# Moving the stream of gathered expert rows by one slot in a two-layer decoder kernel

## The chip, the cores and the metric

The kernel runs on one core of one Trainium2 chip. A core has five engines that run their own instruction lists and wait for each other on semaphores: TensorE (PE, matrix products; its weight loads are shown apart as PEld), VectorE (DVE), ScalarE (ACT), GpSimd (POOL) and SyncE (SP, which only starts transfers). The metric is the device time of one execution in microseconds (us), lower is better. Three runs of the kernel before gave 3475.12, 3476.87 and 3482.71 us; the median, 3476.87 us, is the time to compare with.

## What is computed

Eight sequences (elements) of 256 tokens by 256 features pass through a decoder in float32. The part that the change touches is the third of the five first sublayers, a mixture in which each token picks rows of a table:

```python
x = x + _L0_attn_ref(_layernorm(x), ...)              # a
x = x + _L0_xattn_ref(_layernorm(x), ctx, ctx, ...)   # b
x = x + _L0_ffn_ref(_layernorm(x), ...)               # c
x = x + _L1_attn_ref(_layernorm(x), ...)              # d
x = x + _L1_xattn_ref(_layernorm(x), ctx, mask, ...)  # e
x = x + _L1_ffn_ref(_layernorm(x), ...)               # six local layers

def _L0_ffn_ref(hidden_states, Wq, keys, down_embed, up_embed, Wg, Wu, Wd):   # c
    ...                                    # scores; top 8 by top 8; top 8 of the pairs, 4 heads
    down = down_embed[indices]             # 32 rows for each token
    up = up_embed[indices]
    w = jnp.einsum('btd,bthkd->bthk', hidden_states, down)
    w = jax.nn.silu(w) * jax.nn.softmax(scores, axis=-1)
    experts_states = jnp.einsum('bthk,bthkd->btd', w, up)
    mlp = jax.nn.silu(hidden_states @ Wg.T) * (hidden_states @ Wu.T) @ Wd.T
    return mlp + experts_states
```

## The kernel before

`first_layers` does the five sublayers a to e for the eight elements; `local_layers` then does the six local layers. Each engine's work in `first_layers` is a list of small pieces, written out by hand in the tables `ORDER["tensor"]`, `["scalar"]`, `["vector"]`, `["gpsimd"]` and `["sync"]`. A piece is named by its sublayer, what it does and its element: `c_dot5.1` is sublayer c, half group 5, element 1. An engine runs its list strictly in this order, and each piece waits on semaphores for what it needs. The lists are software pipelined: while sublayer c works on element n, a and b already work on later elements and d and e on element n-1.

**The stream.** The 32 rows of a token come in for 256 tokens as 64 gathers of 128 rows, four gathers to a half group, 16 half groups (0 to 15) to an element. POOL starts them (line 511, `c_gather`*j*), into a ring of four half groups (`RH = 4`): half group j may be started when the PE has used half group j-4 (`rows_used`). Then for each half group DVE forms four dot products (`c_dot`, line 1269), ACT a tanh (`c_tanh`), DVE four coefficients (`c_coef`, lines 1281 and 1282), ACT four diagonal matrices (`c_diag`, line 964), and PE adds the weighted rows into an accumulator (`c_up`, line 743). When all 16 are in, ACT copies the accumulator (`c_fold`, line 974), PE folds it (`c_fold`, line 753), and DVE adds it to x (`c_add`, line 1118). That x is what sublayer d of the same element starts from (`d_stats`).

**The other chain through the same engines.** The gathers of element n can only start when its row numbers are ready (`c_pick1`, the cast at line 1253, semaphore `routed`). These come from sublayer c's norm, which comes from sublayer b's end: DVE `b_spread` (line 1189), POOL `b_root` (a power, line 503), DVE `b_bias` (line 1194), ACT `b_apply`, DVE `b_add` and `c_stats` (line 1102), POOL `c_rstd` (line 498), then ACT, PE and DVE up to `c_pick1`. POOL does the six such roots of a phase between its gathers. Here the **phase of element n** is the time from its row numbers (`c_pick1.n`) to those of element n+1. In the phase of element n the list of DVE runs in turn through the last dots of element n-1, `c_dot0` of element n, `c_add` of element n-1, sublayers d and e of n-1, the end of b for n+1, and the routing of n+1.

Of the kernel before, what the change touches and what calls it, by code (L numbers as in the profile page):

```python
# [42 lines left out]
def first_layers(nc, xall, x_loaded, ident, ident_bf, shared, dram):  # L43
# [31 lines left out]
        c_up4.3 e_v.2 e_hT.2 b_h1.4 e_w.2 b_h0.4 e_q.2 c_up5.3 e_sa.2 c_up6.3 c_y1.3 c_up7.3 e_pT.2 e_o.2 c_up8.3 a_hT.6 c_hT.4 e_y.2 e_cT.3 e_u.2
        c_q0.4 c_q1.4 c_up9.3 c_sa.4 b_cT.5 a_k.6 c_sb.4 c_up10.3 a_q.6 b_hT.5 e_k.3 a_v.6 c_up11.3 a_z.6 c_m0.4 c_m1.4 c_m2.4 c_m3.4 c_up12.3
        c_up13.3 b_g.5 c_m4.4 c_m5.4 c_up14.3 c_m6.4 c_up15.3 c_m7.4 c_fold.3 a_o.6 c_y0.4 c_up0.4 d_hT.3 c_up1.4 d_k.3 d_q.3 a_y.6 d_v.3 d_s.3 b_gt.5
        c_up2.4 b_m0.5 d_pT.3 b_m1.5 d_o.3 b_qa.5 b_qb.5 c_up3.4 b_m2.5 b_m3.5 c_up4.4 e_v.3 e_hT.3 b_h1.5 e_w.3 b_h0.5 e_q.3 c_up5.4 e_sa.3 c_up6.4
# [4 lines left out]
        c_q1.6 c_up9.5 c_sa.6 b_cT.7 c_sb.6 c_up10.5 b_hT.7 e_k.5 c_up11.5 c_m0.6 c_m1.6 c_m2.6 c_m3.6 c_up12.5 c_up13.5 b_g.7 c_m4.6 c_m5.6 c_up14.5
        c_m6.6 c_up15.5 c_m7.6 c_fold.5 c_y0.6 c_up0.6 d_hT.5 c_up1.6 d_k.5 d_q.5 d_v.5 d_s.5 b_gt.7 c_up2.6 b_m0.7 d_pT.5 b_m1.7 d_o.5 b_qa.7 b_qb.7
        c_up3.6 b_m2.7 b_m3.7 c_up4.6 e_v.5 e_hT.5 b_h1.7 e_w.5 b_h0.7 e_q.5 c_up5.6 e_sa.5 c_up6.6 c_y1.6 c_up7.6 e_pT.5 e_o.5 c_up8.6 c_hT.7 e_y.5
        e_cT.6 e_u.5 c_q0.7 c_q1.7 c_up9.6 c_sa.7 c_sb.7 c_up10.6 e_k.6 c_up11.6 c_m0.7 c_m1.7 c_m2.7 c_m3.7 c_up12.6 c_up13.6 c_m4.7 c_m5.7 c_up14.6
# [2275 lines left out]
```

## Time and profile before

| | us |
|---|---|
| median of three runs | 3476.87 |
| the profiled execution, its own time | 3483.59 |
| its span in the trace | 3481.7 |
| time outside the span | 1.9 |
| PE busy (94% of the span) | 3287.7 |
| DVE busy (77%) | 2690.0 |
| POOL busy (65%) | 2249.9 |
| ACT busy (61%) | 2114.0 |

The profiled execution is 6.7 us above the median. The shares are averages over two very different parts, so they do not say what bounds the part that is changed: the chain of waits, the waits of an engine by cause, and the timelines of one phase do. In a timeline row the number in square brackets is the idle time of that engine just before the instruction, with what ended it. Rows of one element's phase stand for all of them where the text says so.

### The profile page before, as it was taken

To read this page: it belongs to the slowest core of one execution; us is meant where nothing else is said; L and a number is where in the kernel's file an instruction comes from. 1 tells how busy PE (TensorE), PEld (TensorE's weight loads), DVE (VectorE), ACT (ScalarE), POOL (GpSimd) and SP (SyncE) were. 2 spreads that over 40 slices of the span, in tenths; PEclk is the share of its full clock that TensorE was granted. 3 is DMA by queue.
4 is the path that set the end of the run, shared out by engine and by line. 5 is a ranking of instruction groups with operands and counts; after the bars stand their busy time and mean duration, and the time that the engine had idled before them with its cause. 6 is when DMAs were issued, how large, how long until landed. Compare 5 with 4: busy or idle time off the path is not lost.

```text
span 3481.7 us, 102040 instructions
## 1 busy us (share of the span) xinstructions
PE 3287.7 (94%) x38106; PEld 2270.1 (65%) x38106; DVE 2690.0 (77%) x8770; ACT 2114.0 (61%) x6700; POOL 2249.9 (65%) x2083
## 2 busy tenths in 40 slices
PE   8899999886789999999999999999999999999998
PEld 6566766563446666666666666666666666666667
DVE  3688878774498888888887878888888788888873
ACT  4455555453266666666666766666766666666663
POOL 1677777676387667667666667667667667667650
PEclk9799999897899999999999999999999999999999
...
GB/s 139 163 189 189 186 179 181 179 186 223 59 188 157 141 180 162 169 162 156 174 163 159 153 157 183 153 183 138 148 195 162 162 157 153 171 182 163 142 151 67
DMA packets 460045, 565.96 MB, mean 163 GB/s; under 512 B 51456, under 2 KB 396320, under 8 KB 458016
## 3 DMA queue, kind: packets, MB, share of 16 engines
...
q14 instruction: 190, 1.56, 0.2%
...
## 4 chain that ended last, share of the span: by engine, by line
PE 69%; issue 2%; DVE 2%; POOL 0%; DMA 0%; ACT 0%; SPq 0%; DVEq 0%; POOLq 0%; ACTq 0%
PE pj L1875 28%; PE pj L1948 13%; PE y_ps L1931 9%; PE y_ps L1957 7%; PE o_ps L1906 6%; PE sc L1891 4%; PE tp L1853 1%; DVE l_probs L2159 0%; DVE l_qk_sin L2119 0%; DVE l_qk_cos L2117 0%; DMA l_qkT<-parked_qk 0%; DVE l_ss L2110 0%; DMA l_qk_gain<-in_gains 0%; DVE l_qk_turned L2143 0%; DVE l_p_turned L2176 0%
## 5 line engine op out<-in xcount | busy, mean ns | idle before, releaser
L1875 PE MATMUL pj<-w_qkv,l_xT 128*128 128x512 f32 x2304 | 1084.9, 608 | 13.5 <-ACT l_qk_sq L1997 10.7
L1816 POOL TENSOR_TENSOR l_qk_rot<-l_qk_cos,l_qk_sin 128x512 f32<-128x512 f32 x376 | 547.4, 1456 | 626.6 <-DVE l_qk_sin L2119 626.1
L1875 PEld LDWEIGHTS pj<-w_qkv,l_xT 128*128 128x128 f32 x2304 | 419.7, 192 | 431.7 <-issue 396.7
L511 POOL DMA_INDIRECT f_rows<-in_emb,f_expert x512 | 505.6, 987 | 225.6 <-issue 142.4
L2006 ACT ACTIVATE l_probs<-l_probs,l_low 128x96 f32<-128x96 f32 x1536 | 553.2, 367 | 5.0 <-DVE l_low L2159 4.4
L2159 DVE CUSTOM_DVE_ANT_0 l_probs<-sc,l_shut,l_r_q 128x96 f32<-128x96 f32 x1536 | 385.0, 308 | 208.6 <-PE sc L1891 208.3
L1948 PE MATMUL pj<-l_xnT,l_w 128*128 128x256 f32 x2112 | 481.1, 380 | 2.8 <-issue 2.8
L1948 PEld LDWEIGHTS pj<-l_xnT,l_w 128*128 128x128 f32 x2112 | 402.9, 191 | 96.4 <-issue 23.2
L1821 POOL TENSOR_TENSOR l_r_q<-l_ssm,l_minus_half 128x8 f32<-128x8 f32 x188 | 337.9, 1797 | 15.7
L1931 PE MATMUL y_ps<-w_o,l_oT 128*128 128x256 f32 x1536 | 339.6, 379 | 1.8 <-ACT l_oT L1978 1.8
L2119 DVE TENSOR_TENSOR l_qk_sin<-l_qk_raw,l_rope 128x512 f32<-128x512 f32 x384 | 337.5, 879 | 0.0
L1821 POOL TENSOR_TENSOR l_r_k<-l_ssm,l_minus_half 128x8 f32<-128x8 f32 x188 | 325.4, 1731 | 15.7
L1978 ACT ACTIVATE l_qk_raw<-pj 128x512 f32<-128x512 f32 x384 | 226.7, 590 | 173.6 <-PE pj L1875 144.4
L1931 PEld LDWEIGHTS y_ps<-w_o,l_oT 128*128 128x128 f32 x1536 | 292.2, 190 | 60.9 <-issue 22.0
L1906 PE MATMUL o_ps<-l_pT,l_v 64*32 64x128 f32 (+1 forms) x12288 | 272.3, 270 | 35.4 <-issue 22.2
L1978 ACT ACTIVATE l_v<-pj 128x512 f32<-128x512 f32 x192 | 113.5, 592 | 311.6 <-PE pj L1875 304.9
L2006 ACT ACTIVATION_READ_ACCUMULATOR l_probs<-l_probs,l_low 128x1 f32 x1536 | 296.5, 193 | 0.0
L2033 ACT ACTIVATE l_gate<-pj,l_ff_cols 128x256 f32<-128x256 f32 (+1 forms) x282 | 132.4, 469 | 262.7 <-PE pj L1948 261.5
L2117 DVE TENSOR_TENSOR l_qk_cos<-l_qk_raw,l_rope 128x512 f32<-128x512 f32 x384 | 278.1, 724 | 0.0
L1906 PEld LDWEIGHTS o_ps<-l_pT,l_v 64*32 64x32 f32 x12288 | 173.3, 107 | 156.2 <-issue 136.2
L2110 DVE TENSOR_REDUCE l_ss<-l_qk_sq 128x8 f32<-128x512 f32 x384 | 256.3, 668 | 15.7 <-POOL l_r_q L1821 10.0
L1957 PE MATMUL y_ps<-l_w,l_hT 128*128 128x256 f32 x1128 | 254.2, 382 | 0.0
...
## 6 DMA issues: line engine op xcount, KB each, us to landing
...
f_rows<-in_emb,f_expert POOLq DMA_INDIRECT x512
...
```

The costliest lines, as they stand in the source:

```text
L511: pool.indirect_dma_start(rows[:, j % RH, k, :], None, dram["emb"], bass.IndirectOffsetOnAxis(ap=expert[:, n % 2, at:at + 1], axis=0)).the ...
L1816: pool.tensor_tensor(qk_rot[:, i % ROTS, :], qk_cos[:, b, :], qk_sin[:, b, :], ALU.add).then_inc(rotated if s == 0 else pool_front, 1)
L1821: pool.tensor_tensor(inv_norm, ssm[:, b, :], minus_half[:, :], ALU.pow).then_inc(pool_front, 1)
L1875: last = pe.matmul(pj[b][:, :], xT[:, k, t * P:(t + 1) * P], w_qkv[:, k, s * INNER + c * 512:s * INNER + (c + 1) * 512], start=(k == 0), s ...
L1906: last = pe.matmul(into[x * DH + d:x * DH + d + BLOCK, :, :], v[rows, par, b // 2, h * DH + d:h * DH + d + BLOCK], pT[rows, u % 2, b // 2, ...
L1931: last = pe.matmul(y_ps[:, t, :], oT[:, k, t * P:(t + 1) * P], w_o[:, k, :], start=(t == 0 and k == 0), stop=(t == TILES - 1 and k == HP - 1))
L1948: last = pe.matmul(pj[b][:, s * SEQ:(s + 1) * SEQ], w_1[:, k, at:at + P], xnT[:, k, :], start=(k == 0), stop=(k == KC - 1))
L1957: last = pe.matmul(y_ps[:, t, :], hT[:, f, t * P:(t + 1) * P], w_2[:, f, :], start=(f == 0), stop=(f == FC - 1))
L1978: return nc.scalar.activation(dst, src, ACT.Copy)
L2006: last = nc.scalar.activation(tile, tile, ACT.Exp, bias=low[:, u % 2, at, t:t + 1], scale=-1.0, accum_out=p_sum[:, u % 2, at, t:t + 1])
L2119: nc.vector.tensor_tensor(pairs, swapped_halves[:, :, ::-1, :], table(1, 0, DH).rearrange("p h (a d) -> p h a d", a=2), ALU.mult).then_inc ...
L2159: last = nc.vector.tensor_tensor_reduce(probs[:, u % 2, at, t * WIDE:(t + 1) * WIDE], sc[x][:, p, t, :], shut[:, t, :], r_q[:, par, t, h:h ...
```

## The change

The tables of all engines but SyncE are rewritten, and each `c_gather` piece of four gathers becomes two pieces of two, `c_ga` and `c_gb`, so that a root can stand between them. In the middle elements the pieces of the stream from half group 5 on (`c_dot`, `c_tanh`, `c_coef`, `c_diag`, `c_up`) stand one slot later among the other pieces, up to half group 15, which now stands where half group 0 of the next element stood alone. On POOL the roots from `e_rstd` to `f_rstd` stand one half group earlier among the gathers (`d_rstd`, behind half group 2, stays), and `c_rstd` half a half group earlier: between the two pairs of one half group. In the streams of elements 1 to 6 everything moves so; in element 0 only `c_rstd.1` does, and in element 7 nothing does. No instruction is added or taken away, and no tile changes.

```diff
     ORDER["vector"] = """
...
-        c_coef4.1 c_dot5.1 e_shift.0 b_qk0.2 b_qk1.2 b_qk2.2 b_qk3.2 c_coef5.1 e_hT.0 c_dot6.1 b_stats.3 c_coef6.1 ...
+        c_coef4.1 e_shift.0 b_qk0.2 b_qk1.2 b_qk2.2 b_qk3.2 e_hT.0 c_dot5.1 b_stats.3 c_coef5.1 b_h0.2 b_h1.2 c_dot6.1 ...
...
-            def gather(j):
+            def gather(j, two):
                 def rows_of(n):
-                    pool.wait_ge(routed, n + 1)
-                    wait(pool, rows_used, HALVES * n + j - RH + 1)
-                    for k in range(HALF):
+                    if two == 0:
+                        pool.wait_ge(routed, n + 1)
+                        wait(pool, rows_used, HALVES * n + j - RH + 1)
+                    for k in range(2 * two, 2 * two + 2):
                         at = j * HALF + k
                         pool.indirect_dma_start(rows[:, j % RH, k, :], None, dram["emb"],
                                                 bass.IndirectOffsetOnAxis(ap=expert[:, n % 2, at:at + 1], axis=0)).then_inc(gathered[j % RH], 16)
                 return rows_of
...
-            do.update({f"c_gather{j}": gather(j) for j in range(HALVES)})
+            do.update({f"c_ga{j}": gather(j, 0) for j in range(HALVES)})
+            do.update({f"c_gb{j}": gather(j, 1) for j in range(HALVES)})
```

On PE, at the end of the stream of element 2 (the start of the phase of element 3), the order before was this; the rows `facc<-f_rows,f_diag` are `c_up`, those with `w_qkv` and `f_hT_c` are `c_m4` to `c_m7`, and the one with `f_pairs` is `c_fold`:

```order
314 L715 MATMUL fp<-f_hT_c,w_qkv 128x256 x8
315 L743 MATMUL facc<-f_rows,f_diag 64x256 x8
316 L715 MATMUL fp<-f_hT_c,w_qkv 128x256 x4
317 L743 MATMUL facc<-f_rows,f_diag 64x256 x8
318 L715 MATMUL fp<-f_hT_c,w_qkv 128x256 x4
319 L753 MATMUL fp<-f_e_p,f_pairs 64x512 x2
320 L605 MATMUL fp<-f_v_ad,f_a_p 128x256 x2
321 L728 MATMUL facc<-w_qkv,f_mT 64x256 x16
```

and now it is this (line numbers are six higher in the changed kernel):

```order
313 L721 MATMUL fp<-f_hT_c,w_qkv 128x256 x8
314 L749 MATMUL facc<-f_rows,f_diag 64x256 x8
315 L721 MATMUL fp<-f_hT_c,w_qkv 128x256 x4
316 L749 MATMUL facc<-f_rows,f_diag 64x256 x8
317 L721 MATMUL fp<-f_hT_c,w_qkv 128x256 x4
318 L749 MATMUL facc<-f_rows,f_diag 64x256 x8
319 L759 MATMUL fp<-f_e_p,f_pairs 64x512 x2
320 L611 MATMUL fp<-f_v_ad,f_a_p 128x256 x2
321 L734 MATMUL facc<-w_qkv,f_mT 64x256 x16
```

The last two `c_up` moved back by one piece each: half group 15 stood ahead of `c_m7`, and stands now between `c_m7` and `c_fold`. On DVE the same shows as `c_m3 c_dot15 c_coef15 c_dot0 a_probs c_add`, where it was `c_dot15 c_m1 c_coef15 c_m2 c_weight b_g c_m3 c_dot0 a_probs c_add`.

On POOL, in the stream of element 4, from the root of sublayer e (`f_rstd_e`) to that of the next b (`f_rstd_b`), the order before was this; an x4 is one half group of gathers, and `f_b_rstd` is `b_root`:

```order
92 L498 TENSOR_TENSOR f_rstd_e<-f_var_eps_e,f_minus_half 128x2
93 L511 DMA f_rows<-in_emb,f_expert 128x512 x12
94 L503 TENSOR_TENSOR f_b_rstd<-f_b_var,f_minus_half 128x8
95 L511 DMA f_rows<-in_emb,f_expert 128x512 x4
96 L498 TENSOR_TENSOR f_rstd_c<-f_var_eps_c,f_minus_half 128x2
97 L511 DMA f_rows<-in_emb,f_expert 128x512 x4
98 L498 TENSOR_TENSOR f_rstd_b<-f_var_eps_b,f_minus_half 128x2
99 L511 DMA f_rows<-in_emb,f_expert 128x512 x16
```

and now:

```order
92 L502 TENSOR_TENSOR f_rstd_e<-f_var_eps_e,f_minus_half 128x2
93 L516 DMA f_rows<-in_emb,f_expert 128x512 x12
94 L507 TENSOR_TENSOR f_b_rstd<-f_b_var,f_minus_half 128x8
95 L516 DMA f_rows<-in_emb,f_expert 128x512 x6
96 L502 TENSOR_TENSOR f_rstd_c<-f_var_eps_c,f_minus_half 128x2
97 L516 DMA f_rows<-in_emb,f_expert 128x512 x2
98 L502 TENSOR_TENSOR f_rstd_b<-f_var_eps_b,f_minus_half 128x2
99 L516 DMA f_rows<-in_emb,f_expert 128x512 x16
```

Between `b_root` and `c_rstd` stood four gathers, and now stand six.

## Rows read from the trace of the kernel before

**Rows 1.** Chain of waits, in order of time, merged: start us, us, what (its earliest long piece)

```profile
916.02 5.95 DMA l_qk_gain<-in_gains
```

**Rows 2.** Who waited for whom, POOL, 97 to 872 us: total us, times, longest us

```profile
POOL f_rows L511 <- DVE f_expert L1253: 56.9, 8, 27.9
...
POOL f_rstd_c L498 <- DVE f_var_eps_c L1102: 10.6, 7, 2.8
...
POOL f_b_rstd L503 <- DVE f_b_var L1189: 3.4, 4, 2.1
```

**Rows 3.** Timeline of DVE, phase of element 3: start us, us, line, operation, [idle before]

```profile
383.27 0.19 DVE L1253 CAST f_expert<-f_expertf 128x64 uint32<-128x64 f32 x1
...
394.25 0.42 DVE L1269 CUSTOM_DVE_ANT_0 f_rows<-f_hc,f_rows 128x256 f32<-128x256 f32 x1 [0.26 <-DVE f_mT L1291]
...
396.41 0.69 DVE L1118 TENSOR_TENSOR x_all<-fp,x_all 128x512 f32<-128x512 f32 x1 [0.16 <-PE fp L753]
...
436.57 0.17 DVE L1189 TENSOR_SCALAR f_b_var<-f_b_squares 128x8 f32<-128x8 f32 x1 [0.38 <-ACT f_b_sq L1024]
...
439.87 0.42 DVE L1269 CUSTOM_DVE_ANT_0 f_rows<-f_hc,f_rows 128x256 f32<-128x256 f32 x1 [2.83 <-DMA f_rows<-in_emb,f_expert]
...
480.03 0.20 DVE L1253 CAST f_expert<-f_expertf 128x64 uint32<-128x64 f32 x1
```

**Rows 4.** Timeline of POOL, the same phase

```profile
383.75 1.02 POOL L511 DMA_INDIRECT f_rows<-in_emb,f_expert  x1 [3.72 <-DVE f_expert L1253]
...
398.78 0.76 POOL L498 TENSOR_TENSOR f_rstd_d<-f_var_eps_d,f_minus_half 128x2 f32<-128x2 f32 x1
...
430.85 0.95 POOL L511 DMA_INDIRECT f_rows<-in_emb,f_expert  x1 [0.30 <-PE facc L743]
...
437.35 1.68 POOL L503 TENSOR_TENSOR f_b_rstd<-f_b_var,f_minus_half 128x8 f32<-128x8 f32 x1
...
447.11 0.71 POOL L498 TENSOR_TENSOR f_rstd_c<-f_var_eps_c,f_minus_half 128x2 f32<-128x2 f32 x1 [2.81 <-DVE f_var_eps_c L1102]
...
480.52 1.02 POOL L511 DMA_INDIRECT f_rows<-in_emb,f_expert  x1 [3.71 <-DVE f_expert L1253]
```

**Rows 5.** Timeline of PE, the same phase

```profile
393.36 2.00 PE L715 MATMUL fp<-f_hT_c,w_qkv 128*128 128x256 f32 x8
...
395.29 1.08 PE L753 MATMUL fp<-f_e_p,f_pairs 128*64 128x512 f32 x4
...
424.88 0.60 PE L541 MATMUL fp<-identity,f_h_be 128*128 128x128 f32 x4
...
478.07 1.96 PE L743 MATMUL facc<-f_rows,f_diag 64*64 64x256 f32 x32
```

**Rows 6.** Stretch of that phase: us, busy of PE PEld DVE ACT POOL, PEclk, DMA

```profile
396.00:432.00 36.00, 36.00 (x313) 26.11 (x313) 30.81 (x129) 25.62 (x80) 27.27 (x29) 1.00 0.70 190
```

**Rows 7.** Timeline of DVE, ACT and PE, the last half group of element 7

```profile
868.65 0.42 DVE L1269 CUSTOM_DVE_ANT_0 f_rows<-f_hc,f_rows 128x256 f32<-128x256 f32 x1 [1.30 <-DMA f_rows<-in_emb,f_expert]
...
870.79 1.06 ACT L964 ACTIVATE f_diag<-f_pairs,f_coef 128x64 f32<-128x64 f32 x4 [0.43 <-DVE f_coef L1282]
...
874.21 1.09 PE L743 MATMUL facc<-f_rows,f_diag 64*64 64x256 f32 x16
...
877.85 0.69 DVE L1118 TENSOR_TENSOR x_all<-fp,x_all 128x512 f32<-128x512 f32 x1 [7.09 <-PE fp L753]
```

**Rows 8.** Timeline of DVE, phase of element 6

```profile
686.72 0.42 DVE L1269 CUSTOM_DVE_ANT_0 f_rows<-f_hc,f_rows 128x256 f32<-128x256 f32 x1 [0.26 <-DVE f_mT L1291]
...
691.77 0.69 DVE L1118 TENSOR_TENSOR x_all<-fp,x_all 128x512 f32<-128x512 f32 x1 [3.58 <-PE fp L753]
```

**Rows 9.** Who waited for whom, DVE, 195 to 772 us, columns as in rows 2

```profile
DVE f_rows L1269 <- DMA f_rows<-in_emb,f_expert: 25.9, 24, 2.8
```

**Rows 10.** A stretch after little matmul work, columns as in rows 6

```profile
442.00:446.00 4.00, 2.30 (x19) 1.93 (x20) 2.06 (x6) 3.67 (x12) 2.00 (x2) 0.50 1.03 183
```

**Rows 11.** Timeline of PE just behind that stretch

```profile
446.32 1.99 PE L743 MATMUL facc<-f_rows,f_diag 64*64 64x256 f32 x16
```

More of the change, by code:

```diff
@@ L75, in first_layers @@
[L75 to L78, printed above, removed]
@@ L83, in first_layers @@
[L83 to L86, printed above, removed]
@@ L169, in first_layers @@
[L169 to L172 removed]
+        c_coef4.1 e_shift.0 b_qk0.2 b_qk1.2 b_qk2.2 b_qk3.2 e_hT.0 c_dot5.1 b_stats.3 c_coef5.1 b_h0.2 b_h1.2 c_dot6.1 b_centre.2 e_s.0 e_low.0
@@ new lines, in first_layers @@
+        b_spread.2 c_coef6.1 c_dot7.1 b_bias.2 e_probs.0 c_coef7.1 b_add.2 c_stats.2 c_shift.2 c_dot8.1 c_dot9.1 c_coef8.1 e_u.0 c_coef9.1 b_shift.3
+        f_stats.0 c_dot10.1 c_s0.2 c_s1.2 c_coef10.1 c_s2.2 c_s3.2 c_dot11.1 c_pair.2 c_dot12.1 c_coef11.1 c_pick0.2 c_coef12.1 c_pick1.2 a_z.4
+        c_dot13.1 c_m0.2 c_coef13.1 c_dot14.1 c_m1.2 c_coef14.1 c_m2.2 c_weight.2 b_g.3 c_m3.2 c_dot15.1 c_coef15.1 c_dot0.2 a_probs.4 c_add.1
+        c_coef0.2 d_stats.1 c_dot1.2 d_shift.1 c_coef1.2 c_m4.2 c_m5.2 c_m6.2 c_m7.2 c_dot2.2 e_mask.1 b_scan.3 a_shift.5 c_coef2.2 c_dot3.2 d_top.1
@@ new lines, in first_layers @@
+        b_g.4 c_m3.3 c_dot15.2 c_coef15.2 c_dot0.3 a_probs.5 c_add.2 c_coef0.3 d_stats.2 c_dot1.3 d_shift.2 c_coef1.3 c_m4.3 c_m5.3 c_m6.3 c_m7.3
+        c_dot2.3 e_mask.2 b_scan.4 a_shift.6 c_coef2.3 c_dot3.3 d_top.2 a_stats.7 a_y.5 c_coef3.3 c_dot4.3 b_gt.4 d_inv.2 d_o.2 e_stats.2 c_coef4.3
+        e_shift.2 b_qk0.4 b_qk1.4 b_qk2.4 b_qk3.4 e_hT.2 c_dot5.3 b_stats.5 c_coef5.3 b_h0.4 b_h1.4 c_dot6.3 b_centre.4 e_s.2 e_low.2 b_spread.4
+        c_coef6.3 c_dot7.3 b_bias.4 e_probs.2 c_coef7.3 b_add.4 c_stats.4 c_shift.4 c_dot8.3 c_dot9.3 c_coef8.3 e_u.2 c_coef9.3 b_shift.5 f_stats.2
@@ new lines, in first_layers @@
+        c_dot6.4 b_centre.5 e_s.3 e_low.3 b_spread.5 c_coef6.4 c_dot7.4 b_bias.5 e_probs.3 c_coef7.4 b_add.5 c_stats.5 c_shift.5 c_dot8.4 c_dot9.4
+        c_coef8.4 e_u.3 c_coef9.4 b_shift.6 f_stats.3 c_dot10.4 c_s0.5 c_s1.5 c_coef10.4 c_s2.5 c_s3.5 c_dot11.4 c_pair.5 c_dot12.4 c_coef11.4
+        c_pick0.5 c_coef12.4 c_pick1.5 a_z.7 c_dot13.4 c_m0.5 c_coef13.4 c_dot14.4 c_m1.5 c_coef14.4 c_m2.5 c_weight.5 b_g.6 c_m3.5 c_dot15.4
+        c_coef15.4 c_dot0.5 a_probs.7 c_add.4 c_coef0.5 d_stats.4 c_dot1.5 d_shift.4 c_coef1.5 c_m4.5 c_m5.5 c_m6.5 c_m7.5 c_dot2.5 e_mask.4 b_scan.6
@@ new lines, in first_layers @@
+        c_weight.6 b_g.7 c_m3.6 c_dot15.5 c_coef15.5 c_dot0.6 c_add.5 c_coef0.6 d_stats.5 c_dot1.6 d_shift.5 c_coef1.6 c_m4.6 c_m5.6 c_m6.6 c_m7.6
+        c_dot2.6 e_mask.5 b_scan.7 c_coef2.6 c_dot3.6 d_top.5 c_coef3.6 c_dot4.6 b_gt.7 d_inv.5 d_o.5 e_stats.5 c_coef4.6 e_shift.5 b_qk0.7 b_qk1.7
+        b_qk2.7 b_qk3.7 e_hT.5 c_dot5.6 c_coef5.6 b_h0.7 b_h1.7 c_dot6.6 b_centre.7 e_s.5 e_low.5 b_spread.7 c_coef6.6 c_dot7.6 b_bias.7 e_probs.5
+        c_coef7.6 b_add.7 c_stats.7 c_shift.7 c_dot8.6 c_dot9.6 c_coef8.6 e_u.5 c_coef9.6 f_stats.5 c_dot10.6 c_s0.7 c_s1.7 c_coef10.6 c_s2.7 c_s3.7
```

161 lines of the change are left out of this document (78 added, 83 removed).

## Prediction

> **What bounds the kernel now.** I read the chain of waits first. Its earliest long piece starts at 916.02 us [rows 1]: what the changed tables order lies ahead of that, and the local layers follow it in order. So a microsecond that the last element loses in the first layers is lost at the end too, and the averages over the whole span (PE 94% busy) say little, since most of that span is local layers.
>
> Next I asked whether POOL, which starts all 64 gathers of an element, is the clock of a phase. In the phase of element 3 twelve gathers take from 383.75 to 398.78, so 15.03 / 12 = 1.25 us each [rows 4], and 64 of them 80 us; six roots of 0.7 to 1.7 us bring that to some 87. The phase lasts 480.03 - 383.27 = 96.8 us [rows 3]. POOL fills the rest by waiting: 3.7 us for the next row numbers at either end of this phase, and 2.81 for DVE's variance ahead of `c_rstd` [rows 4]. POOL is close to being the clock, but it is not.
>
> Third, the timelines of one phase, read from expert to expert. Write E for the row numbers (383.27). DVE reaches `c_dot0` at E+11.0 and `c_add` at E+13.1, and `b_var` at E+53.3 [rows 3]; POOL's `b_root` starts at E+54.1 and `c_rstd` at E+63.8 [rows 4]; then 480.03 - 447.11 = 32.9 us of routing end at the next E [rows 3, 4]. Three stretches, three limits:
>
> - From E to `b_var`, PE. PE's `c_m7` is on until the fold starts at 395.29 [rows 5], and `c_add` follows the fold with only 0.16 us of idle time [rows 3]. From 396 to 432 PE is busy 36.00 us of 36 at the full granted clock, 1.00, while DVE has 30.81, POOL 27.27 and ACT 25.62 [rows 6]. The turn of b's heads at 424.88 [rows 5] is in this row of work.
> - From `b_var` to `c_rstd`, POOL's root and gathers, or DVE's `c_dot8`, which stands ahead of `b_bias` and waited 2.83 us for its rows until 439.87 [rows 3].
> - From `c_rstd` to E, the routing, a chain through ACT, PE and DVE.
>
> **The change part by part.**
>
> *Half group 15 moves behind `c_m3` on DVE and behind `c_m7` on PE.* In the stream of elements 1 to 6 `c_dot15` now stands where only `c_dot0` stood. DVE's work from E to there is as long as before (two half groups, other numbers), so `c_dot15` starts at about E+11.0, 394.25. The fold of the element needs the whole of it: dots, coefficients, diagonals, `c_up15`. Before, this was done long ahead. How long the bare chain is can be read where nothing else is left to do, at the end of element 7: `c_dot15` at 868.65, the diagonals ready at 870.79 + 1.06 = 871.85, so 3.20 us; `c_up15` at 874.21 and `c_add` at 877.85, so 3.64 us [rows 7]. (PE's wait between the two was for other work.) Together 6.84 us: `c_add` comes at 394.25 + 6.84 = 401.09 instead of 396.41 [rows 3], 4.7 later. Is that time given back before `b_var`? DVE has slack and one half group less to do behind `c_add`; PE has neither, since its pieces between the fold and b's heads are the same as before, and it was busy without a gap [rows 6]. So I take all 4.7. The ends: at least PE's one more `c_up` in this stretch, 1.09 us when warm [rows 7]; at most 4.7 plus a late landing. The landing: `c_gather15` waits for the use of half group 11, which now stands where 12 stood, 478.07 + half of 1.96 [rows 5], so its four gathers start near 479.3 and the last at 483.1; the last gather of half group 8 started at 430.85 [rows 4] and DVE got those rows at 439.87 [rows 3], 9.0 later; so rows at 492.1 against a `c_dot15` at 480.03 + 11.0 = 491.0: up to 1.1 more.
>
> The Trainium skill (DMA: Bandwidth & Descriptors, Anatomy of one DMA, SWDGE path) fits one gather by about 2.0 us plus bytes / 436e3; a 262 KB gather would land in an estimated 2.6 us and no row be late. This trace, with 9.0 us, does not agree where gathers queue behind each other, and the sum goes by the trace.
>
> The phases of elements 2 to 5 give 4 x 4.7 = 18.8. In that of element 6 `c_add` waited 3.58 us for the fold anyway and came at 691.77; with `c_dot15` at 686.72 [rows 8] it comes at 693.56, 1.8 later. The phase of element 1 has `c_add` of element 0, whose stream stays. Sum **+21** (5 x 1.09 = 5 at least; 5 x 1.1 = 6 more at most).
>
> *Six gathers instead of four between `b_root` and `c_rstd`.* `b_root` takes 1.68 us [rows 4]; with 6 x 1.25 behind it `c_rstd` cannot start before `b_root` + 9.4. Over the seven norms this is 7 x 2.5 = 17.5 us more of POOL work on that stretch, of which 10.6 us of waiting for the variance [rows 2] are cover. In the phase shown it costs nothing: 447.11 - 437.35 = 9.8 [rows 4] is already over 9.4, and the 2.83 us of `c_dot8`'s wait, which made it so, go. 17.5 - 10.6 is +7; the earlier place of `b_root` itself, which waited for `b_var` in most phases (3.4 us in all [rows 2] are all that POOL waited), takes back little. I take **+6** (+3 to +7). Queued behind `c_rstd` on POOL are the second pair of half group 10 and `b_rstd`; both have slack.
>
> *Rows that are waited for.* From 195 to 772 us DVE waited 24 times for gathered rows, 25.9 us in all, at most 2.8 [rows 9]. A slot of the stream is a half group, 4 x 1.25 = 5 us of POOL, so behind half group 5 these waits should go. What they are worth depends on what is late next: ahead of `b_var` PE is, behind `c_rstd` the scores from PE are, and `c_dot8`'s is in the term above. I take **-3**, between 0 and -13 (half of them).
>
> *The end of a phase.* POOL's `c_gather0` of the next element now stands behind `c_gather15`: 479.3 + 5.0 = 484.3 instead of 480.52 [rows 4], 3.8 later. `c_dot0` now stands behind `c_dot15` and moves back by about 2, and `c_add` by 4.7, so `d_rstd`, 12 gathers behind at 499.4, waits for DVE rather than the reverse. In the last such phase the stream of element 7 starts 0 to 3.8 late, with nothing behind it to take it up: **+2**.
>
> Sum: 21 + 6 - 3 + 2 = **+26**. The profiled execution, 3483.6, becomes 3509.6; it lies 6.7 above the median, which the edit does not touch, so the forecast is 3476.87 + 26 = **3503 us**. By its terms' ends the sum is between 5 + 3 - 13 + 0 = -5 and 27 + 7 + 0 + 4 = +38.
>
> **The rivals.**
>
> *Faster: the rows are the clock.* If PE's unbroken 36 us are only PE work spread thin, and DVE behind late rows sets the phase, then the 25.9 us of rows 9 go, `c_add`'s delay shrinks to 5 x 1.09 = 5, and POOL, with 42 gathers instead of 44 ahead of `c_rstd`, costs nothing: -26 + 5 = -21, 3456 us. For it: 24 waits in six phases [rows 9], and 2.81 us of POOL idling behind one of them [rows 4]. Against it: DVE had 5 us of idle time in 36 while PE had none [rows 6]. It decides if `b_var` keeps its E+53.3 although `c_add` is late. Chance 0.18.
>
> *No change.* The delay of `c_add` is taken up but for 5, `c_rstd` costs 6, and the rows give 8 to 10 back: about +2, 3479 us. For it: one piece of stream less behind `c_add` on DVE. Chance 0.12.
>
> *Slower still: PE's clock falls.* Ahead of the fold PE now stands idle 4.7 - 1.1 = 3.6 us in each phase. After a stretch with 2.30 us of PE work in 4 the granted clock was 0.50 [rows 10], the 1.2 GHz level, and sixteen matmuls of `c_up` took 1.99 us [rows 11] instead of 1.09 [rows 7]. If that happened at the fold, the work behind it would run at the lower level for some us; a loss of 4 us in each of four phases (an estimate, about four such groups at 0.9 more each) is +16, 3519 us. Against it: up to that gap PE was full, where ahead of rows 10 it had been idle for several us. Chance 0.10.
>
> The Trainium skill (TensorE: Matmul & The Clock Gate, Part 1: The HAM clock gate) says that an idle PE falls to 1.2 GHz; rows 10 agree with 0.50, and no row shows it for a gap as short as this one among full work.
>
> **How the numbers follow.** My forecast has 0.60, faster 0.18, no change 0.12, the clock 0.10. A measurement of this kernel tells about 0.2%, 7 us, from no change, so "same" is 3470 to 3484. Faster 0.18, same 0.12, slower 0.60 + 0.10 = 0.70. The likeliest case's own range is 3487 to 3515. The range goes from 3462 (within the faster rival, most of which is left out) to 3525 (the clock and a late landing).
>
> **What would show it.** In the phases of elements 2 to 5 `c_add` at E+17.8 instead of 13.1, with some 3 us of DVE idle for the fold where 0.16 stood, and PE idle 3.6 us for the diagonals of half group 15 ahead of the fold; `b_var` near E+58; `c_rstd` 9.4 behind `b_root` without a wait; `c_dot7`, now ahead of `b_bias`, without a wait for rows; the first long piece of the chain some 26 us later than 916. Wrong would be: `b_var` still at E+53 (then PE was not full, and the first or second rival holds), or a routing stretch clearly under 32.9 us (then late rows stood on that path).

## The result, and the profile after

The changed kernel takes 3518.59 us in the median of four runs (3515.70 to 3524.63), the kernel before 3479.79 in four runs beside them (3475.12 to 3484.00). The ratio is 1.0109, with a 95% interval of 1.0092 to 1.0125: 38.8 us more, between 32 and 43. The profiled execution of the changed kernel took 3524.6 us, 6.0 above its median.

All of it was lost in the first layers. The chain of waits, in order of time (start us, us, what), has its first long piece here, where it was at 916.02 [rows 1]; from there to the end of the span it is 2565.1 us now and 2565.7 before.

```profile
957.68 6.55 DMA l_qk_gain<-in_gains
```

The timelines of DVE and POOL give four points for each phase: the row numbers (E), `c_add`, `b_var` and `c_rstd`. The table holds the stretches between them, before and after, in us:

| phase of element | 0 | 1 | 2 | 3 | 4 | 5 | 6 | sum of differences |
|---|---|---|---|---|---|---|---|---|
| E to `c_add`, before | | 13.05 | 13.11 | 13.14 | 13.32 | 13.17 | 15.09 | |
| after | | 13.05 | 17.87 | 17.80 | 18.70 | 18.81 | 17.49 | **+22.8** |
| `c_add` (phase 0: E) to `b_var`, before | 54.27 | 40.21 | 40.02 | 40.16 | 42.28 | 42.70 | 39.33 | |
| after | 53.59 | 40.39 | 40.11 | 41.74 | 40.75 | 42.13 | 39.42 | **-0.8** |
| `b_var` to `c_rstd`, before | 10.55 | 8.79 | 9.14 | 10.54 | 7.80 | 9.92 | 8.58 | |
| after | 12.54 | 9.78 | 9.81 | 9.81 | 9.77 | 9.82 | 9.77 | **+6.0** |
| `c_rstd` to the next E, before | 32.92 | 32.32 | 32.28 | 32.92 | 33.73 | 33.73 | 32.22 | |
| after | 33.98 | 33.51 | 34.86 | 33.73 | 33.70 | 34.37 | 34.97 | **+9.0** |

These make 37.0 us up to the last row numbers; behind them another 4.6 are lost. Together that is 41.7 = 957.68 - 916.02, the whole of the difference of the two profiled executions (3524.6 - 3483.6 = 41.0).

The -0.8 hides two opposite things. In the kernel before, the stretch is 2 us longer in the phases of elements 4 and 5 than in 2 and 3, and DVE waits there for the rows of `c_dot4` to `c_dot7` (3.8 and 4.5 us in all); in the changed kernel these waits are gone. But PE's granted clock, which was 1.00 over the whole stretch in the phases of elements 1 to 6, is now 0.96, 0.98 and 0.95 in the mean in those of 3, 4 and 5. That the clock took back just what the rows gave is a reading of these numbers; no run separates the two.

**The end of the stream.** This is the phase of element 3 now, from the timeline of DVE (start us, us, line, operation, [idle before]), as in [rows 3]:

```profile
396.17 0.20 DVE L1259 CAST f_expert<-f_expertf 128x64 uint32<-128x64 f32 x1
...
407.07 0.43 DVE L1275 CUSTOM_DVE_ANT_0 f_rows<-f_hc,f_rows 128x256 f32<-128x256 f32 x1 [0.18 <-DVE f_mT L1297]
...
413.97 0.69 DVE L1124 TENSOR_TENSOR x_all<-fp,x_all 128x512 f32<-128x512 f32 x1 [2.19 <-PE fp L759]
...
455.71 0.17 DVE L1195 TENSOR_SCALAR f_b_var<-f_b_squares 128x8 f32<-128x8 f32 x1 [0.38 <-ACT f_b_sq L1030]
...
499.25 0.20 DVE L1259 CAST f_expert<-f_expertf 128x64 uint32<-128x64 f32 x1
```

and of PE, as in [rows 5], with a windows row across the gap (us; busy of PE, PEld, DVE, ACT, POOL; PEclk; DMA):

```profile
406.20 1.99 PE L721 MATMUL fp<-f_hT_c,w_qkv 128*128 128x256 f32 x8
410.42 1.09 PE L749 MATMUL facc<-f_rows,f_diag 64*64 64x256 f32 x16 [2.22 <-ACT f_diag L970]
412.84 1.08 PE L759 MATMUL fp<-f_e_p,f_pairs 128*64 128x512 f32 x4 [1.33 <-ACT f_e_p L980]
```

```profile
404.00:408.00 4.00, 4.00 (x30) 2.71 (x28) 3.37 (x13) 0.96 (x5) 3.09 (x4) 1.00 0.68 189
408.00:412.00 4.00, 1.29 (x17) 0.60 (x16) 2.84 (x16) 1.56 (x6) 3.09 (x4) 1.00 0.76 197
412.00:416.00 4.00, 3.16 (x18) 1.65 (x20) 1.92 (x7) 1.92 (x8) 3.08 (x4) 1.00 0.78 197
```

`c_dot15` starts at E+10.9 without waiting for rows, `c_add` comes 6.90 us behind it and at E+17.8, and DVE stands idle 2.19 us for the fold. PE waits 2.22 us for the diagonals of half group 15 and then 1.33 us for ACT's copy ahead of the fold. Its clock does not fall here: PEclk is 1.00 in all three rows.

At the same place in the phases of elements 4 and 5 it does. Here is the phase of element 4, where E is 499.25, PE and DVE and a windows row:

```profile
513.50 1.09 PE L749 MATMUL facc<-f_rows,f_diag 64*64 64x256 f32 x16 [2.21 <-ACT f_diag L970]
515.93 1.98 PE L759 MATMUL fp<-f_e_p,f_pairs 128*64 128x512 f32 x4 [1.33 <-ACT f_e_p L980]
...
517.95 0.69 DVE L1124 TENSOR_TENSOR x_all<-fp,x_all 128x512 f32<-128x512 f32 x1 [1.67 <-PE fp L759]
```

```profile
516.00:520.00 4.00, 4.00 (x12) 1.71 (x14) 2.21 (x8) 1.06 (x5) 2.69 (x3) 0.58 1.01 188
```

The gaps are the same (2.21 and 1.33 us), and the fold starts at E+16.7 as in the phase of element 3. But the granted clock is now 0.58 in the mean, the fold takes 1.98 us instead of 1.08, and `c_add`, which waits for it, comes 0.9 us later. In the phase of element 5 the fold takes 1.98 us too. So the difference is 5.4 and 5.6 us in these two phases and 4.7 in the two before. (`c_dot0`, which stands between `c_dot15` and `c_add`, waits 0.6 to 2.0 us for its own rows in all four, but DVE is ready 1.7 to 2.9 us before the fold is.)

**Behind `b_root`.** POOL, the phase of element 2, where the four rows of gathers between are left out:

```profile
351.76 1.66 POOL L507 TENSOR_TENSOR f_b_rstd<-f_b_var,f_minus_half 128x8 f32<-128x8 f32 x1 [0.74 <-DVE f_b_var L1195]
353.62 1.02 POOL L516 DMA_INDIRECT f_rows<-in_emb,f_expert  x1 [0.20 <-issue]
...
360.33 0.96 POOL L516 DMA_INDIRECT f_rows<-in_emb,f_expert  x1 [0.30 <-issue]
361.31 0.73 POOL L502 TENSOR_TENSOR f_rstd_c<-f_var_eps_c,f_minus_half 128x2 f32<-128x2 f32 x1
```

`c_rstd` comes 9.55 us behind `b_root` and waits for nothing; it is now DVE that waits for it. In the stream of element 0 `c_rstd.1` moved the other way than the section on the change says, half a half group back, behind six gathers instead of four: 2.0 of the 6.0 us of this line of the table stand in the phase of element 0. These are the waits of 195 to 772 us (total us, times, longest us), which holds six phases of the kernel before and not quite six of the longer ones (`f_shift_c` has 16.8 us over six here); in the kernel before, `f_shift_c` waited 5.0 us for the same root, DVE 25.9 for rows [rows 9], and POOL not once for `e_rstd`'s variance:

```profile
DVE f_shift_c L1116 <- POOL f_rstd_c L502: 14.0, 5, 2.8
...
DVE f_rows L1275 <- DMA f_rows<-in_emb,f_expert: 4.2, 5, 2.0
...
POOL f_rstd_e L502 <- DVE f_var_eps_e L1108: 30.3, 6, 6.5
```

**The routing behind `c_rstd`.** PE in the same phase, first the kernel before, then the changed one:

```profile
353.08 0.66 PE L541 MATMUL fp<-identity,f_hc 128*128 128x128 f32 x4 [0.34 <-ACT f_hc L1003]
353.66 1.07 PE L875 MATMUL fp<-f_e_wo,f_e_o 128*32 128x256 f32 x16
...
356.20 3.62 PE L559 MATMUL fp<-f_hT_c,f_c_wq 128*128 128x256 f32 x16
```

```profile
363.41 1.11 PE L547 MATMUL fp<-identity,f_hc 128*128 128x128 f32 x4 [3.74 <-ACT f_hc L1009]
364.45 1.94 PE L881 MATMUL fp<-f_e_wo,f_e_o 128*32 128x256 f32 x16
...
368.94 3.73 PE L565 MATMUL fp<-f_hT_c,f_c_wq 128*128 128x256 f32 x16
```

and the windows rows of the changed kernel there:

```profile
356.00:360.00 4.00, 2.62 (x36) 1.85 (x36) 2.62 (x7) 1.85 (x7) 3.19 (x3) 1.00 0.90 187
360.00:364.00 4.00, 0.59 (x3) 0.59 (x4) 1.93 (x12) 1.46 (x4) 3.18 (x5) 0.79 0.87 203
364.00:368.00 4.00, 4.00 (x25) 2.30 (x24) 1.24 (x8) 1.40 (x4) 3.48 (x4) 0.50 0.63 172
368.00:372.00 4.00, 4.00 (x17) 3.40 (x16) 2.61 (x12) 2.19 (x8) 1.94 (x3) 0.86 0.64 200
```

With `c_rstd` late, PE has nothing to do for 3.74 us ahead of the turn of sublayer c's rows (363.41; idle before it, ended by ACT), and the granted clock goes from 1.00 to 0.50, the 1.2 GHz level. What follows takes 1.11 and 1.94 us where it took 0.66 and 1.07. The queries (`c_q`, on `f_c_wq`) start 7.63 us behind `c_rstd` (361.31) and not 5.21 (356.20 - 350.99): 2.4 of the 2.6 us by which this stretch grew in this phase.

The other phases tell the same, and also what the kernel before did. From the turn to the end of the queries its mean granted clock was 1.00 in the phases of elements 1, 2 and 6, with stretches of 32.2 to 32.3 us, and 0.71 to 0.88 in those of 0, 3, 4 and 5, with 32.9 to 33.7. In the changed kernel it is 0.62 to 0.79 in all seven, with 33.5 to 35.0. So the lower clock was no new thing on this path: the change spread it from four phases to all. In the phase of element 4, where both have 0.79, the stretch did not grow.

### The profile page after: what moved, and what is told of

Same layout as the page of the kernel before. It is cut to its first block, busy times and chain, and to the rows that moved or that the text cites. A ratio compares the mean times of both kernels' runs of the same rounds, so it can differ in the third digit from the quotient of the medians.

```text
span 3522.8 us, 102034 instructions
## 1 busy us (share of the span) xinstructions
PE 3297.9 (94%) x38106; PEld 2270.9 (64%) x38106; DVE 2693.6 (76%) x8770; ACT 2116.8 (60%) x6700; POOL 2252.3 (64%) x2083
## 4 chain that ended last, share of the span: by engine, by line
PE 67%; issue 2%; DVE 2%; POOL 1%; DMA 0%; ACT 0%; SPq 0%; DVEq 0%; POOLq 0%
PE pj L1881 27%; PE pj L1954 13%; PE y_ps L1937 9%; PE y_ps L1963 7%; PE o_ps L1912 6%; PE sc L1897 4%; PE tp L1859 1%; DVE l_probs L2165 0%; DVE l_qk_turned L2149 0%; DVE l_qk_sin L2125 0%; DVE l_qk_cos L2123 0%; DVE l_ss L2116 0%; DVE l_p_turned L2182 0%; DMA l_qk_gain<-in_gains 0%; DMA l_qkT<-parked_qk 0%
```

## The experiments

Theory A is the prediction's, with sizes from the table: three separate losses, (1) the late half group 15, (2) the six gathers ahead of `c_rstd`, (3) PE's clock behind a late `c_rstd`. Theory B is that the stream as a whole costs by being one slot later, and the rest only follows it. The runs stood on four chips, each with runs of the kernel before beside them: its median was 3496.6 us on the chip of `e1_pool_back` to `e4_warm` and on that of `after_again` to `e7_bias_first`, 3480.1 on that of `e8_apply_first` to `e10_apply_warm` and 3482.3 on that of `e11_root_early`. So each run is compared with those on its own chip. The diffs show the lists in the stream of one element; the others change alike.

### One half of the edit at a time

POOL's list put back:

```diff
-c_ga5.1 c_gb5.1 e_rstd.0 c_ga6.1 c_gb6.1 c_ga7.1 c_gb7.1 c_ga8.1 c_gb8.1 b_root.2 c_ga9.1 c_gb9.1 c_ga10.1 c_rstd.2 c_gb10.1 b_rstd.3
+c_ga5.1 c_gb5.1 c_ga6.1 c_gb6.1 e_rstd.0 c_ga7.1 c_gb7.1 c_ga8.1 c_gb8.1 c_ga9.1 c_gb9.1 b_root.2 c_ga10.1 c_gb10.1 c_rstd.2 c_ga11.1 c_gb11.1 b_rstd.3
```

> The changed kernel with POOL's list alone put back to the order of before (gathers still in pairs): c_rstd again four gathers behind b_root. Theory A (the loss is three separate things: half group 15 standing ahead of the fold, 23 us and 4 to 5 more behind the last element; six gathers ahead of c_rstd, 6 us; and a lower PE clock behind the late c_rstd, 9 us): c_rstd comes about 7.6 us behind b_var instead of 9.8, the routing stretch falls from some 34 to some 32.5 us, and the time is about 3497 us, 17 over before. Theory B (the stream being one slot later costs, POOL's list only follows it): 3514 us or more.

Measured: 3524.1 us, 1.0070 (1.0047 to 1.0093) of before. By the ratio 24 us are left without POOL's new list, between what the two theories gave (17 and 34). The routing stretches sum to 232.0 us (239.1 in the changed kernel, 230.1 before). But `c_rstd` did not come at 7.6 behind `b_var` as expected: 8.9 to 10.8 in the phases of elements 1 to 6. POOL waited for PE to give buffers of the ring free, since the old list asks for gathers that the later stream has no room for yet; it waited 10.8 us for that in the kernel before. Waits of POOL, 195 to 772 us:

```profile
POOL f_rows L515 <- PE facc L748: 78.6, 40, 5.5
```

POOL's list alone, the other lists as before:

```diff
 ORDER["tensor"], ORDER["scalar"], ORDER["vector"]: as before
-c_gather6.1 e_rstd.0 c_gather7.1 c_gather8.1 c_gather9.1 b_root.2 c_gather10.1 c_rstd.2 c_gather11.1 b_rstd.3
+e_rstd.0 c_ga6.1 c_gb6.1 c_ga7.1 c_gb7.1 c_ga8.1 c_gb8.1 b_root.2 c_ga9.1 c_gb9.1 c_ga10.1 c_rstd.2 c_gb10.1 b_rstd.3
```

> The lists of PE, ACT and DVE as before, POOL's list as in the changed kernel (pairs, roots one half group earlier, six gathers between b_root and c_rstd). Theory A: c_add stays 13.1 us behind the row numbers; c_rstd later by about 1 us in each of seven norms, and PE idle longer and so at the lower clock behind it: 7 to 16 us over before, 3487 to 3496 us. Theory B: within 3 us of before, about 3480.

Measured: 3534.37 us, 1.0101 (1.0076 to 1.0126). Both theories are wrong here. This half alone costs as much as the whole edit. Waits of 195 to 772 us:

```profile
DVE f_rows L1273 <- DMA f_rows<-in_emb,f_expert: 76.9, 37, 4.8
...
POOL f_rstd_e L500 <- DVE f_var_eps_e L1106: 33.3, 6, 7.3
POOL f_b_rstd L505 <- DVE f_b_var L1193: 30.2, 5, 8.0
```

POOL stands 5.6 us in each phase waiting for the variance of e, and 6 in five of them for that of b, with the gathers queued behind; DVE then waits 76.9 us for rows instead of 25.9 [rows 9], and `c_add` to `b_var` takes 44.4 to 48.6 us, the routing 245.3 in all. In the changed kernel POOL waits as long for `e_rstd` (30.3 us), but the dots behind stand a slot later and DVE waits only 4.2 us for rows. So the losses do not add by halves: 24 and 35 us alone by the ratios, 35 to 38 together. The later stream pays for the earlier roots, and the other way round.

### Half group 15

`e1_pool_back` with half groups 11 to 15 back in their places:

```diff
-f_stats.1 c_dot10.2 c_s0.3 c_s1.3 c_coef10.2 c_s2.3 c_s3.3 c_dot11.2 c_pair.3 c_dot12.2
+f_stats.1 c_dot10.2 c_dot11.2 c_s0.3 c_coef10.2 c_s1.3 c_coef11.2 c_s2.3 c_s3.3 c_dot12.2 c_pair.3 c_dot13.2
...
-c_dot13.2 c_m0.3 c_coef13.2 c_dot14.2 c_m1.3 c_coef14.2 c_m2.3 c_weight.3 b_g.4 c_m3.3 c_dot15.2 c_coef15.2 c_dot0.3 a_probs.5 c_add.2
+c_dot14.2 c_m0.3 c_coef14.2 c_dot15.2 c_m1.3 c_coef15.2 c_m2.3 c_weight.3 b_g.4 c_m3.3 c_dot0.3 a_probs.5 c_add.2
```

> As e1_pool_back, but only half groups 5 to 10 stand one slot later; half group 10 catches up ahead of the first top-8 search, and 11 to 15 stand where they stood before, so half group 15 is again three pieces ahead of the fold. Theory A: c_add comes back to 13.1 us behind the row numbers (18 in the changed kernel), 21 to 23 us less than e1_pool_back, against up to 9 us for the one more half group ahead of the top-8 search: 3475 to 3486 us. Theory B: within 5 us of e1_pool_back.

Measured: 3502.26 us, 1.0017 (1.0000 to 1.0034), and 21.8 us under `e1_pool_back` on the same chip. E to `c_add` is 13.0, 13.5, 13.8, 13.3 and 14.3 us in the phases of elements 2 to 6, where it was 18.8, 18.7, 18.7, 18.8 and 17.3: 24.3 us less in all. That is loss (1), cause and size, with two limits: five half groups went back and not 15 alone, and 3.6 of the 24.3 us are the clock at the fold, which took 1.97 us in four phases of `e1_pool_back` and takes 1.08 here. Against before, 6 us are left by the ratio.

### PE's clock behind `c_rstd`

The first try:

```diff
+            def keep_warm(n, k):
+                for _ in range(k):
+                    pe.matmul(acc[n % 2][:, 0, 0:P], ident[:, :], ident[:, :], start=True, stop=True, skip_group_check=True)
...
+                if piece == "c_hT" and n > 1:
+                    keep_warm(n, 18)
```

> The changed kernel with 18 matmuls of 128x128 on the identity (about 2.8 us at full clock, into an accumulator that is not in use) on PE ahead of the turn of sublayer c's normed rows, c_hT, of elements 2 to 7, where PE waits 3.3 to 4.3 us for ACT. Theory A: the granted clock stays near 1.00 there, the stretch from c_rstd to the row numbers falls from 33.5 to 35.0 us to about 32.5, and the time by 6 to 9 us, to about 3511. Rival (the stretch is long for its order of pieces, not for the clock): 3518 us or, if the added matmuls are in the way, more.

The accumulator is in use after all, so the added matmuls change the output of sublayer c; the other instructions are those of the changed kernel. Measured: 3538.41 us, 1.0126 (1.0098 to 1.0153), no gain. The added work took 4.2 to 4.3 us and not 2.8, and 4.95 and 5.26 in the phases of elements 2 and 5. In these two and in that of 3 the clock had already fallen ahead of `c_up6`; there the added work ended late and held the turn back, to 4.9 to 5.7 us behind `c_rstd` instead of 2.1, and the stretch took 35.1 to 35.9 us. In the phases of elements 1, 4 and 6 it took 32.1 to 32.4. So the try was too long, and its split spoke for the clock. The second is shorter, starts one gap earlier, and writes to a bank that is free:

```diff
+                if piece == "c_up6" and 1 <= n <= 6: keep_warm("e_pT", n - 1, 10)
+                if piece == "c_hT" and n > 1: keep_warm("c_hT", n, 10)
```

> The changed kernel itself once more, on the chip of the three runs beside it: 1.011 of the time before by the first measurement, some 38 us, with the same stretches (c_add 17.8 us behind the row numbers, c_rstd 9.5 behind b_root, 33.5 to 35 us of routing).

> The changed kernel with ten more matmuls of 128x128 on the identity (about 2.3 us at full clock, into a bank that is free) ahead of c_up6, where PE waits 3.1 us, and ten ahead of c_hT, where it waits 3.3 to 4.3 us. Theory A (the routing stretch grew by PE's clock): the granted clock stays near 1.00 from b_var to the scores, the stretch from c_rstd to the row numbers is about 32.3 us in every phase instead of 33.5 to 35, and the time falls by 9 to 12 us. Rival (it grew for its order of pieces): no less than the changed kernel beside it.

Measured: the changed kernel 3531.23 us, 1.0101 (1.0084 to 1.0119), 34.7 over before on this chip. Its `c_add` comes at E+17.6 to E+19.5, later than expected, as the fold takes 1.97 us, at the lower clock, in all four phases of elements 2 to 5 here; the other stretches are near what was expected. With the added matmuls 3518.04, 1.0070 (1.0051 to 1.0089), 13.2 less. The routing stretches sum to 228.3 us and not 237.5, which is 9.2 of the 13.2; the rest lies between E and `b_var` and is not explained. In the phases of elements 1 to 5 PE is at 1.00 from the turn to the queries and the stretch takes 32.0 to 32.5 us (32.8 to 34.8 without the matmuls); in that of 6 the clock fell all the same, and it takes 33.8. Windows rows around the turn in the phase of element 2, the changed kernel first:

```profile
362.00:366.00 4.00, 1.57 (x20) 0.88 (x19) 1.12 (x8) 0.24 (x1) 3.18 (x5) 1.00 0.87 184
366.00:370.00 4.00, 3.10 (x21) 1.50 (x22) 2.81 (x18) 1.28 (x5) 3.48 (x4) 0.62 0.91 211
```

```profile
358.00:362.00 4.00, 3.44 (x36) 2.86 (x28) 1.13 (x6) 0.21 (x1) 3.19 (x5) 1.00 0.68 203
362.00:366.00 4.00, 3.06 (x28) 2.08 (x29) 2.77 (x18) 2.59 (x9) 3.48 (x4) 1.00 0.62 164
```

Work that computes nothing made the kernel faster, by giving PE 1.00 instead of 0.62 (a mean over 4 us in which the clock went from 1.00 to 0.50). That shows loss (3). The Trainium skill (TensorE: Matmul & The Clock Gate, Part 1: The HAM clock gate) says that an idle PE goes back to 1.2 GHz; these rows agree.

### The place of `c_rstd`

```diff
-b_root.2 c_ga9.1 c_gb9.1 c_ga10.1 c_rstd.2 c_gb10.1 b_rstd.3
+b_root.2 c_ga9.1 c_gb9.1 c_rstd.2 c_ga10.1 c_gb10.1 b_rstd.3
```

> The changed kernel with c_rstd moved on POOL's list alone: behind the second pair of half group 9, four gathers behind b_root as before, instead of six. Theory A: c_rstd comes 7.3 us behind b_root instead of 9.5, since the variance is there 7.5 us behind b_var; 7 x 2.2 = 15 us less, and a little more where PE's clock holds: 12 to 20 us under the changed kernel. Rival (rows that come later by c_rstd's place, or another wait, take the gain): less than 5 us.

Measured: 3513.03 us, 1.0057 (1.0038 to 1.0076), 18.2 under the changed kernel beside it. `b_var` to `c_rstd` sums to 59.2 us instead of 72.7, and the routing to 229.1 instead of 237.5, without any added matmul. The phase of element 2, POOL and PE:

```profile
345.98 1.66 POOL L506 TENSOR_TENSOR f_b_rstd<-f_b_var,f_minus_half 128x8 f32<-128x8 f32 x1 [0.74 <-DVE f_b_var L1194]
...
353.52 0.71 POOL L501 TENSOR_TENSOR f_rstd_c<-f_var_eps_c,f_minus_half 128x2 f32<-128x2 f32 x1 [0.53 <-DVE f_var_eps_c L1107]
```

```profile
355.60 0.66 PE L546 MATMUL fp<-identity,f_hc 128*128 128x128 f32 x4 [1.30 <-ACT f_hc L1008]
356.19 1.07 PE L880 MATMUL fp<-f_e_wo,f_e_o 128*32 128x256 f32 x16
```

`c_rstd` waits for the variance again (0.53), PE for the turn only 1.30 us, and PE's next product takes 1.07 us. So (2) and (3) have one cause, the two gathers too many ahead of `c_rstd`, and half of the edit's loss on this chip is that one place: 18 of 35 us. E to `c_add` stays about as long as in the changed kernel (17.4 to 18.8 us in the phases of elements 2 to 6), so the rest goes with (1), of which `c_rstd`, now earlier than in the kernel before (59.2 us against 65.3 in the table, which is of another chip), pays back some.

### What is better than both

In the kernel before, `c_dot8` waits for rows ahead of `b_bias` [rows 3]. The first exchange, on DVE, was not enough:

```diff
-b_spread.3 c_coef7.2 c_dot8.2 b_bias.3 e_probs.1
+b_spread.3 c_coef7.2 b_bias.3 c_dot8.2 e_probs.1
```

> The kernel before with one pair of pieces exchanged on DVE: b_bias stands ahead of c_dot8 instead of behind it, so that the wait of c_dot8 for its rows (1.1 to 2.8 us in most phases) lies beside ACT's b_apply. Theory: the variance for c_rstd comes about 7.6 us behind b_var in every phase instead of 7.6 to 10.3, c_rstd with it, and the time is 6 to 11 us under before. Rival: c_dot8 then holds b_add back by as much, no change.

Measured: 3500.58 us, 1.0012 (1.0002 to 1.0021), a little slower. The variance for `c_rstd` stands 9.1 us behind `b_var` in five of the seven phases, and 9.8 and 10.3 in the others. ACT's timeline shows why: `c_tanh8` stands ahead of `b_apply` on its list and waits for `c_dot8`.

```profile
348.51 0.20 ACT L955 ACTIVATE f_tanhs<-f_dots 128x4 f32<-128x4 f32 x1 [1.65 <-DVE f_dots L1268]
348.62 2.74 ACT L1029 ACTIVATE f_b_u<-f_b_u,f_b_shift,f_b_rstd 128x64 f32<-128x64 f32 x8
```

```diff
-c_diag7.2 c_tanh8.2 b_apply.3 e_pT.1
+c_diag7.2 b_apply.3 c_tanh8.2 e_pT.1
```

> e7_bias_first with one exchange more, on ACT: b_apply ahead of c_tanh8, which waits for c_dot8 and stood ahead of it, so that the exchange on DVE could not shorten the chain. Theory: the variance is now there 7.5 us behind b_var (9.1 in e7_bias_first, 7.6 to 10.3 before), c_rstd at about 7.8 behind b_var, and the time is 6 to 12 us under before. Rival (rows that come late are then waited for further down): within 3 us of before.

Measured: 3473.78 us, 0.9985 (0.9975 to 0.9996): 6.3 us under before. The variance is there 8.0 to 8.7 us behind `b_var` in the phases of elements 1 to 6, and `b_var` to `c_rstd` sums to 59.7 us instead of the 65.3 of the table. This is the only one whose interval lies below the kernel before, and only just. Matmuls to keep PE warm add nothing to it:

```diff
+                if piece == "c_up7" and 1 <= n <= 6: keep_warm("e_pT", n - 1, 10)
+                if piece == "c_hT" and n > 1: keep_warm("c_hT", n, 6)
```

> e8_apply_first with ten more matmuls on the identity ahead of c_up7 and six ahead of c_hT, as in e5_warm. Theory: the routing stretch is 32.1 us in every phase where it was 32.2 to 33.9; 3 to 6 us under e8_apply_first. Rival: with c_rstd on time PE waits too little for its clock to fall, no difference.

Measured: 3476.87 us, 0.9991 (0.9980 to 1.0001), no gain on `e8_apply_first`. That is the rival's time, but its reason is half of it. In `e8_apply_first` PE is at 1.00 from the turn to the queries in five of seven phases, so there was little to win. With the added matmuls it is so in all seven, and yet the routing sums to 232.8 us instead of 227.9: in the phases of elements 1 to 3 the added work, begun while the clock was still low, stands in the way of the turn, which comes 3.9 to 4.1 us behind `c_rstd` instead of 2.1 to 2.7. The phase of element 2, where `c_rstd` starts at 345.08, a windows row and PE:

```profile
344.00:348.00 4.00, 4.00 (x28) 2.77 (x28) 3.07 (x17) 1.46 (x4) 2.42 (x3) 0.50 0.62 146
```

```profile
347.17 2.12 PE L903 MATMUL fp<-identity 128*128 128x128 f32 x12
349.13 0.60 PE L539 MATMUL fp<-identity,f_hc 128*128 128x128 f32 x4
```

### Both losses taken back

`e3_end_back` with POOL's roots early:

```diff
-c_ga8.1 c_gb8.1 c_ga9.1 c_gb9.1 b_root.2 c_ga10.1 c_gb10.1 c_rstd.2 c_ga11.1 c_gb11.1 b_rstd.3
+c_ga8.1 c_gb8.1 b_root.2 c_ga9.1 c_gb9.1 c_rstd.2 c_ga10.1 c_gb10.1 c_ga11.1 c_gb11.1 b_rstd.3
```

> e3_end_back (half groups 5 to 10 one slot later, 11 to 15 where they were) with b_root behind half group 8 and c_rstd four gathers behind it. Theory A: without the late fold and without the late c_rstd nothing of the loss is left; c_rstd 7.8 us behind b_var instead of 8.9 to 10.8 in e3_end_back, 8 to 10 us less than that, so 2 to 6 us under before. Rival (the later half groups 5 to 10 cost by themselves): 3 us or more over before.

Measured: 3513.64 us, 1.0090 (1.0072 to 1.0108). `c_rstd` is where it was expected, 7.8 us behind `b_var`, but the routing takes 37.4 to 39.5 us in six phases. DVE waited there for b's root, which I had left behind half group 11:

```profile
DVE f_shift_b L1114 <- POOL f_rstd_b L500: 25.2, 5, 5.5
```

So that root was moved too:

```diff
-c_rstd.2 c_ga10.1 c_gb10.1 c_ga11.1 c_gb11.1 b_rstd.3
+c_rstd.2 c_ga10.1 b_rstd.3 c_gb10.1 c_ga11.1 c_gb11.1
```

> e9_both_back with b_rstd moved on POOL's list from behind half group 11 to behind the first pair of half group 10, two gathers behind c_rstd. In e9_both_back DVE waited 25.2 us in five phases for b_rstd ahead of the top-8 search. Theory A (nothing of the loss is left once half group 15 and c_rstd are back): the routing stretch falls from 37 to 39.5 us to about 33, 25 to 31 us less in all, within 4 us of before. Rival (half groups 5 to 10 later cost by themselves): 6 us or more over before.

Measured: 3515.01 us, 1.0095 (1.0080 to 1.0110). Nothing gained. The wait for the root is gone, and the wait for rows is in its place:

```profile
DVE f_rows L1273 <- DMA f_rows<-in_emb,f_expert: 38.8, 19, 4.2
...
POOL f_b_rstd L505 <- DVE f_b_var L1193: 34.4, 6, 7.1
```

POOL stands 5 to 7 us in each phase for `b_var` with the gathers of half groups 9 and on behind it, and `c_dot10` and `c_dot11`, which here stand early, then wait 1.3 to 2.4 and 3.6 to 4.2 us. Theory A's last claim, that nothing is left once (1) and (2) are taken back, falls, though (1) was not wholly taken back: `c_add` comes at E+14.8 to E+15.9 in the phases of elements 2 to 5 of both kernels. That is 7 us of their loss; the routing has 34 more than the table's kernel before, and `b_var` to `c_rstd` gives 8 back. In these kernels an early root on POOL's list did no harm only where the dots behind it were late.

## Why the prediction was right, and where it was short

**The time.** The forecast was 3503 us, +26; measured were 3518.59, +38.8, inside the range of 3462 to 3525. The direction was right, and two thirds of the size. Two of the four terms were right, one was too small, one did not show in the sum, and 9.0 us stood in no term. That the time is within 1 us of the 3519 of the rival on PE's clock at the fold is chance: most of what was lost beyond the forecast was lost elsewhere.

**Half group 15: right.** The forecast chain of 6.84 us measured 6.90, `c_add` came at E+17.8 as written, with PE idle 3.55 us where 3.6 were said, and the sum was 22.8 us for 21. Of these, 1.8 are the fold at the lower clock in the phases of elements 4 and 5, which was the rival's mechanism and not this term's; the late landing of half group 15, for which up to 1.1 us were allowed, did not come in any of these phases. `e3_end_back` shows the cause.

**Six gathers: right in the sum.** +6.0 for +6, `c_rstd` 9.5 us behind `b_root` in the phases of elements 1 to 6 for 9.4. (1.68 and 6 x 1.25 make 9.2; the rest is 0.2 us ahead of the first gather.) By phase it goes from +2.0 to -0.7.

**The rows: they came in time, and the sum does not show it.** I took -3. DVE's waits for rows fell from 25.9 us to 4.2, as said, but `c_add` to `b_var` is only 0.2 us shorter over the phases with a `c_add` in front, and 0.7 in that of element 0. Where PE was full without such a wait, in the phase of element 2, there was nothing to win, as the prediction said (40.0 us before, 40.1 after). In those of 4 and 5 there was, and PE's lower clock stands beside it with the opposite sign.

**The term that was left out: PE's clock.** The prediction put the lower clock into a rival, at the fold, with 0.10. There it came in two phases of four, and on another chip, in `after_again`, in all four; ahead of `c_add` it cost 0.9 us each time, and what it cost behind was not separated. In the sum it had no place at all, and the stretch from `c_rstd` to the next row numbers was left at its 32.9 us. That stretch grew by 9.0 us in seven phases, because PE waits 1.5 to 4.3 us ahead of the turn for a late `c_rstd`, and works at 0.50 for part of the way from there to the queries. [rows 10] and [rows 11] had shown PE at 0.50 right up to this stretch, and the prediction used them for another place; its 32.9 us came from a phase that held some of the lower clock already, where others without it had 32.2. Whoever adds a wait on the path must ask which engine starves behind it, and at what clock it starts again. `e5_warm` and `e6_rstd_four` show the cause.

**The end: too small.** +2 was taken, 4.6 measured; 3.2 of it is `c_add` of element 6, which comes at E+15.8 instead of 12.6 in the phase of element 7.

**POOL "is close to being the clock, but it is not": true for both kernels.** Where POOL stands for a root, the gathers behind the root start late: 5.7 us in each phase in `e11_root_early` and 11 in `e2_pool_alone`, which are 33 and 35 us over before by the ratios. Even there POOL is not the clock of the whole phase: in `e2_pool_alone` it still waits 4.6 us for the row numbers in the mean. The faster rival spoke of rows as the clock; rows set the pace only behind such a wait.

What stays open: why the chips with 3496.6 us took some 16 us longer for the kernel before, which left no trace on them. The changed kernel did. In `after_again` its first layers are 11.1 us longer than in its first trace and its local layers 1.1; DVE waits 18.6 us for rows in the same window instead of 4.2, and the clock falls at the fold in four phases instead of two. So rows come later there; why is not shown. The split of the gathers into pairs was not run alone; `e3_end_back`, which has it, is 6 us over before by the ratio.
